# The four sums of activations move to GpSimd, the sums of weights to VectorE

## The chip, the cores and the metric

One Trainium2 chip, eight cores. Every core runs the same program on one of the eight sequences; no core waits for another. The metric is the device time in microseconds of the slowest core. Lower is better.

## The reference, cut to what matters

```
x = x + attn(layernorm(x), W)          # causal attention of one head; adds its own input once more
h = gelu(z)                            # z: two small block-diagonal products ("rails") of layernorm(x), 16384 wide
out = x + h @ w_cproj.T                # [2048, 16384] @ [16384, 1024] on each core
```

The last product is most of the work, and the change is there.

## The kernel before, in words

Each engine has a program of its own, written out by hand in order; semaphores are the only link between them. A first stage (to about 275 us) computes the attention. The second stage computes `h @ w_cproj.T` in 64 blocks: 16 units of 1024 columns of `h` each (`u`), and in each unit four blocks of rows (`Bk`, four to a unit). The loads and sums of weights are per unit, everything else per block. A block has two halves (`j`), each for two tiles of 128 rows.

A half computes a 2x2 product of tiles with seven products instead of eight. The seven are p1 to p7, and TensorE runs them in the order p1, p5, p7, p6, p3, p2, p4, each four matmuls (`t_product`, L555). They need

- the tiles A11, A21, A12, A22 of the activations `h[i]`, which ScalarE writes with two Gelus per block (L943), one block ahead: the first writes A11 and A21, the second A12 and A22;
- four sums of them: S3 = A11-A21, S1 = A21+A22 (written over A21), S2 = S1-A11, S4 = A12-S2. S1 is for p5, S3 for p7, S2 for p6, S4 for p3;
- the tiles B11, B12 (`wlo`), B21, B22 (`whi`) of the weights, and four sums of them: T1 = B12-B11, T3 = B22-B12 (written over B12), T2 = B22-T1, T4 = B21-T2.

`S2`, `S3`, `S4`, `h`, `wlo`, `whi` and `T` are there twice: a block or unit is computed while the next one is prepared.

TensorE's results lie in four PSUM banks, of which three go round. VectorE adds each from PSUM to `x_t` or `U` (`v_drain`, L736, six in a half), and the next product in that bank waits for it: p6 for the first drain, p3 for the second, p4 for the third, the next half's p1, p5 and p7 for the other three. Between the drains VectorE makes the four sums of the next block's activations, at four fixed places: S3 behind the third drain of the first half, S1, S2 and S4 behind the first, second and fourth drain of the second half (L690 to L707). ScalarE handles the bank of p2.

GpSimd, in each unit but the last, waits for the last block of the unit before, issues the eight loads of the next unit's weights (L301, L307), and makes the four sums of these weights in pieces of 128x512 (`g_diff`, L312): T1 and T3 in the second block, behind VectorE's S4 (L774), T2 and T4 in the third. The first unit's T1 and T3 are also GpSimd's, its T2 and T4 VectorE's. In the last unit GpSimd adds `U` to `x_t` as the tiles become final: three adds for each of seven tiles, then two more (`g_add_U`, L287). SyncE stores what is final behind each of these adds, and VectorE's last two drains wait for add 22 and add 23 (`g_fin`, L728, L730).

Of the kernel before, what the change touches and what calls it, by code (L numbers as in the profile page):

```python
# [10 lines left out]
ALU = mybir.AluOpType  # L11
# [4 lines left out]
NU = 16  # L16
# [5 lines left out]
def build_nc():  # L22
# [16 lines left out]
    def sem(name):  # L39
        return es.enter_context(nc.semaphore(name))  # L40
# [50 lines left out]
    def A11(i): return h[i][:, 0, :, 0, :]  # L91
    def A21(i): return h[i][:, 0, :, 1, :]
# [5 lines left out]
    def B21(i): return whi[i][:, :, 0:512]  # L98
    def B22(i): return whi[i][:, :, 512:1024]
# [15 lines left out]
    d_l2 = [sem("d_l2_%d" % q) for q in range(NT)]  # L115

    g_const, g_iota, g_mz, g_mask = sem("g_const"), sem("g_iota"), sem("g_mz"), sem("g_mask")
    g_t1, g_xl2, g_T, g_fin = sem("g_t1"), sem("g_xl2"), sem("g_T"), sem("g_fin")

    p_lnT, p_vmm, p_kmm = sem("p_lnT"), sem("p_vmm"), sem("p_kmm")  # L120
# [36 lines left out]

    def gT(u, n):  # L160
        return n if u == 0 else 4 * u - 2 + n


    def values_at(qt):
# [52 lines left out]
    def gpsimd_program(e):  # L217
        for c in range(2):
            e.dma_start(out=wv_bf[:, c, :], in_=wvT_h[c * 128:(c + 1) * 128, :]).then_inc(d_wv[c], 16)
        e.memset(ceps[:], EPS)  # L220
        e.memset(chalf[:], -0.5)
        e.memset(cneg1[:], -1.0)
        e.memset(cone[:], 1.0).then_inc(g_const, 1)
        e.iota(colc[:], pattern=[[1, 128]], channel_multiplier=0,
               allow_small_or_imprecise_dtypes=True)
        e.iota(rowi[:], pattern=[[0, 1]], channel_multiplier=1,
               allow_small_or_imprecise_dtypes=True).then_inc(g_iota, 1)
        for c in range(2, NCH):
            e.dma_start(out=wv_bf[:, c, :], in_=wvT_h[c * 128:(c + 1) * 128, :]).then_inc(d_wv[c], 16)
        e.wait_ge(v_eye, 1)  # L230
        e.memset(colc[:], 0.0).then_inc(g_mz, 1)
        e.wait_ge(g_mz, 1)
        e.affine_select(out=colc[:], in_=colc[:], pattern=[[-1, 128]], compare_op=ALU.is_ge,
                        fill=NEG, channel_multiplier=1).then_inc(g_mask, 1)
        for q in range(NT):
            e.wait_ge(a_xl, q + 1)
            e.wait_ge(a_t1s, q + 1)
            e.tensor_scalar(out=x_t[:, q, :], in0=x_t[:, q, :], scalar1=t1s[:, q:q + 1],
                            scalar2=nmr[:, q:q + 1], op0=ALU.mult, op1=ALU.add).then_inc(g_t1, 1)
            if 4 <= q < 4 + NCH:  # L240
                c = q - 4
                e.dma_start(out=wk_bf[:, c, :], in_=wkT_h[c * 128:(c + 1) * 128, :]).then_inc(d_wk, 16)
        e.wait_ge(p_vmm, NT)
        e.dma_start(out=abA[:].rearrange("p c h k -> p (c h k)"), in_=abp_h[0:128, :]).then_inc(d_ab, 16)
        e.dma_start(out=abB[:].rearrange("p c h k -> p (c h k)"), in_=abp_h[128:256, :]).then_inc(d_ab, 16)
        for q in range(NT):
            if q == 11:
                e.wait_ge(p_pv, 8)
                g_load_wlo(e, 0)
            if q == 12:  # L250
                e.wait_ge(p_smm, NT)
                g_load_whi(e, 0)
                g_T1(e, 0)
            if q == 13:
                g_T3(e, 0)
            g_norm2(e, q)
        for Bk in range(NB - 4):
            u, b = Bk // 4 + 1, Bk % 4
            if b == 0:
                if u == 1:  # L260
                    e.wait_ge(p_pv, NT)
                else:
                    e.wait_ge(p_cpz, 56 * (u - 1))
                g_load_wlo(e, u)
                g_load_whi(e, u)
            if b == 1:
                e.wait_ge(v_s4, Bk + 2)
                g_T1(e, u)
                g_T3(e, u)
            if b == 2:  # L270
                e.wait_ge(v_s4, Bk + 2)
                g_T2(e, u)
                g_T4(e, u)
        for tt in range(7):
            pi = 8 * (NU - 1) + tt
            e.wait_ge(v_cpe, 6 * pi + 4)
            g_add_U(e, x_t[:, tt + 8, 512:1024], tt)
            e.wait_ge(v_cpe, 6 * pi + 5)
            g_add_U(e, x_t[:, tt, 512:1024], tt)
            e.wait_ge(v_cpe, 6 * pi + 6)  # L280
            g_add_U(e, x_t[:, tt + 8, 0:512], tt)
        e.wait_ge(v_cpe, 6 * (8 * NU - 1) + 3)
        g_add_U(e, x_t[:, 7, 512:1024], 7)
        g_add_U(e, x_t[:, 15, 0:512], 7)
# [25 lines left out]
    def g_diff(e, out, a, b):  # L310
        for z in range(4):
            i = e.tensor_tensor(out=out[:, z, :], in0=a[:, z, :], in1=b[:, z, :], op=ALU.subtract)  # L312
        return i

    def g_T1(e, u):
        i = u % 2
        e.wait_ge(d_wlo[i], 64 * (u // 2 + 1))
        g_diff(e, T1[i], B12(i), B11(i)).then_inc(g_T, 1)

    def g_T3(e, u):  # L320
        i = u % 2
        e.wait_ge(d_whi[i], 64 * (u // 2 + 1))
        e.wait_ge(g_T, gT(u, 1))
        g_diff(e, T3(i), B22(i), B12(i)).then_inc(g_T, 1)

    def g_T2(e, u):
        i = u % 2
        g_diff(e, T2[i], B22(i), T1[i]).then_inc(g_T, 1)

    def g_T4(e, u):  # L330
        i = u % 2
        e.wait_ge(g_T, gT(u, 3))
        g_diff(e, T4[i], B21(i), T2[i]).then_inc(g_T, 1)

# [221 lines left out]
        i.then_inc(p_cpz, 1)  # L558


    def t_p1(e, Bk, j):
        u, pi = Bk // 4, 2 * Bk + j
        if pi >= 1:
            e.wait_ge(v_cpe, 6 * pi - 2)
        if j == 0:
            e.wait_ge(a_gelu, 2 * Bk + 1 if Bk else 2)
            e.wait_ge(d_wlo[u % 2], 64 * (u // 2 + 1))
        t_product(e, 0, A11(Bk % 2), B11(u % 2), j, True)


    def t_p5(e, Bk, j):
        u, pi = Bk // 4, 2 * Bk + j
        if pi >= 1:
            e.wait_ge(v_cpe, 6 * pi - 1)
        if j == 0:
            e.wait_ge(v_s1, Bk + 1)
            e.wait_ge(g_T, gT(u, 1))
        t_product(e, 1, S1(Bk % 2), T1[u % 2], j, True)


    def t_p7(e, Bk, j):
        u, pi = Bk // 4, 2 * Bk + j
        if pi >= 1:
            e.wait_ge(v_cpe, 6 * pi)
        if j == 0:
            e.wait_ge(v_s3, Bk + 1)
            e.wait_ge(g_T, gT(u, 2))
        t_product(e, 2, S3[Bk % 2], T3(u % 2), j, True)


    def t_p6(e, Bk, j):
        u, pi = Bk // 4, 2 * Bk + j
        e.wait_ge(v_cpe, 6 * pi + 1)
        if j == 0:
            e.wait_ge(v_s2, Bk + 1)
            if u == 0:
                e.wait_ge(v_T, 1)
            else:
                e.wait_ge(g_T, gT(u, 3))
        t_product(e, 0, S2[Bk % 2], T2[u % 2], j, False)  # L600


    def t_p3(e, Bk, j):
        u, pi = Bk // 4, 2 * Bk + j
        e.wait_ge(v_cpe, 6 * pi + 2)
        if j == 0:
            e.wait_ge(v_s4, Bk + 1)
            e.wait_ge(d_whi[u % 2], 64 * (u // 2 + 1))
        t_product(e, 1, S4[Bk % 2], B22(u % 2), j, False)

# [9 lines left out]
    def t_p4(e, Bk, j):  # L620
        u, pi = Bk // 4, 2 * Bk + j
        e.wait_ge(v_cpe, 6 * pi + (4 if pi == 8 * NU - 1 else 3))
        if j == 0:
            if u == 0:
                e.wait_ge(v_T, 2)
            else:
                e.wait_ge(g_T, gT(u, 4))
        t_product(e, 2, A22(Bk % 2), T4[u % 2], j, False)


    def vector_program(e):
# [49 lines left out]
        for Bk in range(NB):  # L681
            for j in range(2):
# [4 lines left out]
                v_drain(e, pi, 1, 0, x_t[:, tt, 0:512])  # L687
                if pi == 0:
                    v_attend(e, NT - 1)
                if 1 <= Bk < NB - 1 and j == 1:  # L690
                    v_S1(e, Bk + 1)
                v_drain(e, pi, 2, 1, x_t[:, tt + 8, 512:1024])
                if 1 <= Bk < NB - 1 and j == 1:
                    v_S2(e, Bk + 1)
                if Bk == 0 and j == 1:
                    v_S3(e, 1)
                e.wait_ge(v_cpe, 6 * pi + 2)
                v_drain(e, pi, 3, 2, x_t[:, tt + 8, 512:1024])
                if 1 <= Bk < NB - 1 and j == 0:
                    v_S3(e, Bk + 1)  # L700
                if pi < 8:
                    e.wait_ge(p_cpz, 7 * pi + 4)
                    e.tensor_copy(out=U[:, tt, :], in_=bank(0)).then_inc(v_cpe, 1)
                else:
                    v_drain(e, pi, 4, 0, U[:, tt, :])
                if 1 <= Bk < NB - 1 and j == 1:
                    v_S4(e, Bk + 1)  # L707
                if Bk == 0 and j == 1:
                    v_S1(e, 1)
                v_drain(e, pi, 5, 1, x_t[:, tt, 512:1024])  # L710
# [43 lines left out]
    def v_S1(e, Bk):  # L754
        i = Bk % 2
        e.wait_ge(a_gelu, 2 * Bk + 2)
        e.wait_ge(v_s3, Bk + 1)
        e.tensor_tensor(out=S1(i), in0=A21(i), in1=A22(i), op=ALU.add).then_inc(v_s1, 1)
# [224 lines left out]
```

## Time and profile before

| | |
|---|---|
| median of three runs | 1099.0 us |
| profiled execution, its time | 1099.52 us |
| its span on the slowest core | 1097.8 us |
| spans of the eight cores | 1093.2 to 1097.8 us |
| busy: TensorE, VectorE, ScalarE, GpSimd | 98%, 72%, 44%, 40% |
| granted TensorE clock, mean of the eight cores | 0.996 to 0.999 |

The times in the rows are those of the profiled execution on its slowest core, counted from the start of its span. PE is TensorE, DVE is VectorE, ACT is ScalarE and POOL is GpSimd. Instructions overlap a little with the next one of their engine, so that a row's start is at times up to 0.2 us ahead of the end of the row before; the matmuls of TensorE above all are pipelined.

### The profile page before, as it was taken

What the parts mean: (1) busy time and instruction counts of PE and PEld (TensorE: products, weight loads), DVE (VectorE), ACT (ScalarE), POOL (GpSimd) and SP (SyncE); (2) the same over time, 40 slices, a digit from 0 to 9 for tenths busy, and PEclk for the clock granted to TensorE, in tenths of its full rate; (3) what the DMA queues carried; (4) which work ended last, traced back from release to release, by engine and by line L of the source; (5) the groups of instructions that cost most, each with busy time, mean ns of one, the idle gap of its engine ahead of it and who ended that gap; (6) DMA issues with size and microseconds to landing.
All of it is one profiled execution on the core that took longest, in us unless ns stands there. A gap on an engine that the chain in (4) does not pass through costs nothing.

```text
span 1097.8 us, 17671 instructions; the slowest of 8 cores (1093.2 to 1097.8 us)
## 1 busy us (share of the span) xinstructions
PE 1078.9 (98%) x5396; PEld 471.4 (43%) x5396; DVE 785.9 (72%) x1208; ACT 478.7 (44%) x620; POOL 438.9 (40%) x461
## 2 busy tenths in 40 slices
PE   7999999999999999999999999999999999999998
PEld 4434444444444444444444444444444444444443
DVE  3730255448887877888777878788878878887876
ACT  3723332226544444444444444444444444444442
POOL 3420011043644352616262625343443526161655
PEclk9999999999999999999999999999999999999999
DMA  9954024374540505040504042231405040505034
GB/s 191 248 79 78 13 42 73 62 114 85 87 70 8 78 1 77 1 78 1 78 1 78 12 66 29 50 44 34 68 11 77 2 78 1 77 1 78 1 125 183
DMA packets 68168, 67.99 MB, mean 62 GB/s; under 512 B 44144, under 2 KB 44144, under 8 KB 67824
## 3 DMA queue, kind: packets, MB, share of 16 engines
q0 software_dynamic: 21024, 39.86, 23.4%
q1 hardware_dynamic: 47056, 27.01, 9.9%
q8 instruction: 50, 0.82, 0.3%
q14 instruction: 38, 0.31, 0.1%
HBM read 88.08 MB, written 8.39 MB: 88 GB/s over the span
## 4 chain that ended last, share of the span: by engine, by line
PE 94%; DMA 2%; issue 1%; DVE 1%; ACT 1%; POOLq 0%; POOL 0%; SPq 0%; DVEq 0%; ACTq 0%
PE PS L555 71%; PE PS L495 5%; PE PS L480 5%; PE PS L523 5%; PE PS L464 4%; PE PS L547 4%; DMA x_t<-x 1%; DMA xl_fm<-xlroll 1%; DVE negmax L802 0%; PE PS L446 0%; DVE x_t L736 0%; ACT vt L908 0%; PE PS L510 0%; POOLq L947 0%; ACT xlroll L836 0%
## 5 line engine op out<-in xcount | busy, mean ns | idle before, releaser
L736 DVE TENSOR_TENSOR x_t<-PS,x_t 128x512 f32<-128x512 f32 x640 | 439.7, 688 | 162.4 <-PE PS L555 160.1
L943 ACT ACTIVATE h<-PS 128x2048 bf16<-128x2048 f32 x128 | 240.2, 1877 | 187.3 <-PE PS L547 187.3
L555 PE MATMUL PS<-T,h 128*128 128x512 bf16 x1024 | 263.5, 380 | 0.0
L312 POOL TENSOR_TENSOR T<-wlo 128x512 bf16<-128x512 bf16 x64 | 72.4, 1158 | 293.0 <-DVE S L774 284.7
L312 POOL TENSOR_TENSOR T<-whi,T 128x512 bf16<-128x512 bf16 x120 | 139.0, 1189 | 54.8 <-DVE S L774 52.6
L904 ACT COPY x_t<-PS 128x512 f32<-128x512 f32 x128 | 74.6, 583 | 188.5 <-PE PS L555 188.5
L555 PEld LDWEIGHTS PS<-T,h 128*128 128x128 bf16 x1024 | 95.1, 98 | 120.2 <-issue 14.0
L555 PE MATMUL PS<-whi,S 128*128 128x512 bf16 x512 | 131.3, 379 | 1.3 <-DVE x_t L736 1.0
L555 PE MATMUL PS<-whi,h 128*128 128x512 bf16 x512 | 132.1, 380 | 0.2 <-ACT PS L900 0.2
L555 PE MATMUL PS<-T,S 128*128 128x512 bf16 x512 | 131.4, 379 | 0.1
L555 PE MATMUL PS<-wlo,h 128*128 128x512 bf16 x512 | 131.4, 379 | 0.0
L555 PE MATMUL PS<-wlo,S 128*128 128x512 bf16 x512 | 131.4, 379 | 0.0
L900 ACT COPY PS<-x_t 128x512 f32<-128x512 f32 x128 | 75.7, 591 | 79.9 <-DVE x_t L736 79.9
L736 DVE TENSOR_TENSOR U<-PS,U 128x512 f32<-128x512 f32 x120 | 81.7, 681 | 0.6 <-PE PS L555 0.6
L312 POOL TENSOR_TENSOR wlo<-whi,wlo 128x512 bf16<-128x512 bf16 x64 | 78.4, 1255 | 4.7 <-DMA whi<-wcT 2.2
L555 PEld LDWEIGHTS PS<-whi,S 128*128 128x128 bf16 x512 | 48.4, 97 | 65.5 <-issue 13.4
L555 PEld LDWEIGHTS PS<-T,S 128*128 128x128 bf16 x512 | 49.9, 98 | 61.2 <-issue 1.7
L555 PEld LDWEIGHTS PS<-wlo,h 128*128 128x128 bf16 x512 | 50.1, 98 | 60.4
L555 PEld LDWEIGHTS PS<-wlo,S 128*128 128x128 bf16 x512 | 50.0, 98 | 60.4 <-issue 0.2
L295 POOL TENSOR_SCALAR xlroll<-x_t,rstd,nmr 128x1024 bf16<-128x1024 f32 x15 | 18.7, 1251 | 134.1 <-ACT nmr L935 134.1
L555 PEld LDWEIGHTS PS<-whi,h 128*128 128x128 bf16 x512 | 45.0, 98 | 60.1 <-issue 14.3
L464 PE MATMUL PS<-wv_bf,xl_fm 128*128 128x512 bf16 x256 | 60.5, 393 | 6.2 <-DVE xl_fm L789 3.7
(83 smaller groups left out, 945.6 us busy)
## 6 DMA issues: line engine op xcount, KB each, us to landing
wlo<-wcT POOLq DMA_DIRECT2D x64, 256.0 KB, 7.3
whi<-wcT POOLq DMA_DIRECT2D x64, 256.0 KB, 11.5
x_t<-x SPq DMA_DIRECT2D x16, 512.0 KB, 10.5
y<-x_t SPq DMA_DIRECT2D x18, 256.0 KB, 2.1
y<-x_t SPq DMA_DIRECT2D x7, 512.0 KB, 2.7
wv_bf<-wvT POOLq DMA_DIRECT2D x8, 256.0 KB, 15.3
wk_bf<-wkT POOLq DMA_DIRECT2D x8, 256.0 KB, 8.0
abA<-abp POOLq DMA_DIRECT2D x1, 1024.0 KB, 11.2
```

Source lines behind the costliest of these rows:

```text
L295: e.tensor_scalar(out=xl2(q), in0=x_t[:, q, :], scalar1=rstd[:, q:q + 1], scalar2=nmr[:, q:q + 1], op0=ALU.mult, op1=ALU.add).then_inc(g_x ...
L312: i = e.tensor_tensor(out=out[:, z, :], in0=a[:, z, :], in1=b[:, z, :], op=ALU.subtract)
L464: i = e.matmul(PS[:, po + eh * 512: po + eh * 512 + 512], xl_fm[:, c, qt * 128:(qt + 1) * 128], wv_bf[:, c, eh * 512:(eh + 1) * 512], star ...
L480: i = e.matmul(bank(bk + kbb), wk_bf[:, c, j * 128:(j + 1) * 128], xl_fm[:, c, t0:t0 + 512], start=(c == 0), stop=(c == NCH - 1))
L495: i = e.matmul(PS[:, kb * 512: kb * 512 + wdt], xl_fm[:, c, q * 128:(q + 1) * 128], kf[:, c, kb * 512: kb * 512 + wdt], start=(c == 0), st ...
L523: i = e.matmul(bank(4 + 2 * (q % 2) + eh), PT_of(q)[:, kt, :], vt[:, kt, eh * 512:(eh + 1) * 512], start=(kt == 0), stop=(kt == q))
L547: i = e.matmul(bank(bk + zi).rearrange("p (s t) -> p s t", s=2), railw[r0:r0 + 32, cc, hh, :], rows[r0:r0 + 32], start=True, stop=True)
L555: i = e.matmul(bank(bk), A[:, z, j * 128:(j + 1) * 128], B[:, z, :], start=(first and z == 0), stop=(z == 3), skip_group_check=True)
L736: e.tensor_tensor(out=acc, in0=bank(bk), in1=acc, op=ALU.add).then_inc(v_cpe, 1)
L900: e.copy(out=bank(3), in_=x_t[:, pi % 8, 0:512]).then_inc(a_pre, 1)
L904: e.copy(out=x_t[:, pi % 8, 0:512], in_=bank(3)).then_inc(a_out, 1)
L943: e.activation(out=h[Bk % 2][:, R % 2, :, :, :].rearrange("p z s t -> p z (s t)"), in_=bank(bk, 4).rearrange("p (z k) -> p z k", k=512), f ...
```

## The change

From the third block on, GpSimd makes S3, S1, S2 and S4 of the next block (`g_sums`), each in two instructions of 128x2x256. It does so in every block, behind the loads where a unit begins, and also in the last unit: the final adds come behind all of these sums. VectorE makes the sums of weights from the second unit on (`v_weight_sums`), each in two instructions of 128x1024, at the places where the sums of activations were, in the second and third block of each unit. What the products compute is the same.

```diff
-        for Bk in range(NB - 4):
-            u, b = Bk // 4 + 1, Bk % 4
-            if b == 0:
+        for Bk in range(NB - 1):
+            if Bk % 4 == 0 and Bk < NB - 4:
+                u = Bk // 4 + 1
...
                 g_load_wlo(e, u)
                 g_load_whi(e, u)
-            if b == 1:
-                e.wait_ge(v_s4, Bk + 2)
-                g_T1(e, u)
-                g_T3(e, u)
-            if b == 2:
-                e.wait_ge(v_s4, Bk + 2)
-                g_T2(e, u)
-                g_T4(e, u)
+            if Bk >= 1:
+                g_sums(e, Bk + 1)
         for tt in range(7):
...
+    def g_sums(e, Bk):
+        i = Bk % 2
+        e.wait_ge(a_gelu, 2 * Bk + 1)
+        g_sum(e, S3[i], A11(i), A21(i), ALU.subtract).then_inc(g_s3, 1)
+        e.wait_ge(a_gelu, 2 * Bk + 2)
+        e.wait_ge(g_s3, Bk - 1)
+        g_sum(e, S1(i), A21(i), A22(i), ALU.add).then_inc(g_s1, 1)
+        e.wait_ge(g_s1, Bk - 1)
+        g_sum(e, S2[i], S1(i), A11(i), ALU.subtract).then_inc(g_s2, 1)
+        e.wait_ge(g_s2, Bk - 1)
+        g_sum(e, S4[i], A12(i), S2[i], ALU.subtract).then_inc(g_s4, 1)
+
+    def g_sum(e, out, a, b, op):
+        for z in (0, 2):
+            i = e.tensor_tensor(out=out[:, z:z + 2, :], in0=a[:, z:z + 2, :], in1=b[:, z:z + 2, :], op=op)
+        return i
...
-                if 1 <= Bk < NB - 1 and j == 1:
-                    v_S1(e, Bk + 1)
+                if j == 1:
+                    v_weight_sums(e, Bk, 1)
                 v_drain(e, pi, 2, 1, x_t[:, tt + 8, 512:1024])
...
+    def v_weight_sums(e, Bk, k):
+        u, b = Bk // 4 + 1, Bk % 4
+        if u == NU or b not in (1, 2):
+            return
+        i, z = u % 2, 2 * (k % 2)
...
+        n = e.tensor_tensor(out=out[:, z:z + 2, :], in0=x0[:, z:z + 2, :], in1=x1[:, z:z + 2, :],
+                            op=ALU.subtract)
+        if k % 2 == 1:
+            n.then_inc(v_T, 1)
```

On GpSimd before, two units in a row; the numbers behind a name are those of its buffer (`T_0`, `S_0` and `wlo_83` are the first of two). L301 and L307 are the loads, L312 the sums of weights:

```order
L301 DMA wlo_84<-wcT 128x1024 x4
L307 DMA whi_86<-wcT 128x1024 x4
L312 TENSOR_TENSOR T_1_88<-wlo_84 128x512 x4
L312 TENSOR_TENSOR wlo_84<-whi_86,wlo_84 128x512 x4
L312 TENSOR_TENSOR T_1_90<-whi_86,T_1_88 128x512 x4
L312 TENSOR_TENSOR T_1_92<-whi_86,T_1_90 128x512 x4
```

GpSimd now, at the same place, with the sums of the block before the unit and of its first block (L336 is `g_sum`):

```order
L336 TENSOR_TENSOR S_0_97<-h_93 128x512 x2
L336 TENSOR_TENSOR h_93<-h_93 128x2x256 x2
L336 TENSOR_TENSOR S_0_95<-h_93 128x512 x2
L336 TENSOR_TENSOR S_0_99<-h_93,S_0_95 128x512 x2
L296 DMA wlo_84<-wcT 128x1024 x4
L302 DMA whi_86<-wcT 128x1024 x4
L336 TENSOR_TENSOR S_1_98<-h_94 128x512 x2
L336 TENSOR_TENSOR h_94<-h_94 128x2x256 x2
L336 TENSOR_TENSOR S_1_96<-h_94 128x512 x2
L336 TENSOR_TENSOR S_1_100<-h_94,S_1_96 128x512 x2
```

The loads have come between two blocks' sums, and sixteen pieces of weight sums for each unit have given way to eight halves in every block.

On GpSimd at the end of the program, before (the last sums of weights and the 23 final adds):

```order
L307 DMA whi_86<-wcT 128x1024 x4
L312 TENSOR_TENSOR T_1_88<-wlo_84 128x512 x4
L312 TENSOR_TENSOR wlo_84<-whi_86,wlo_84 128x512 x4
L312 TENSOR_TENSOR T_1_90<-whi_86,T_1_88 128x512 x4
L312 TENSOR_TENSOR T_1_92<-whi_86,T_1_90 128x512 x4
L287 TENSOR_TENSOR x_t<-x_t,U 128x512 x23
```

and now, with the sums of the last block (L282 is `g_add_U`):

```order
L336 TENSOR_TENSOR S_1_98<-h_94 128x512 x2
L336 TENSOR_TENSOR h_94<-h_94 128x2x256 x2
L336 TENSOR_TENSOR S_1_96<-h_94 128x512 x2
L336 TENSOR_TENSOR S_1_100<-h_94,S_1_96 128x512 x2
L282 TENSOR_TENSOR x_t<-x_t,U 128x512 x23
```

The adds stood behind the sums of weights, which end a unit before the last; they now stand behind S4 of the last block.

On VectorE in the second block of a unit, before (from S3 on; L736 are the drains):

```order
L752 TENSOR_TENSOR S_0_97<-h_93 128x1024
L736 TENSOR_TENSOR U<-PS,U 128x512
L736 TENSOR_TENSOR x_t<-PS,x_t 128x512 x3
L758 TENSOR_TENSOR h_93<-h_93 128x4x256
L736 TENSOR_TENSOR x_t<-PS,x_t 128x512
L765 TENSOR_TENSOR S_0_95<-h_93 128x1024
L736 TENSOR_TENSOR x_t<-PS,x_t 128x512
L736 TENSOR_TENSOR U<-PS,U 128x512
L774 TENSOR_TENSOR S_0_99<-h_93,S_0_95 128x1024
```

and now (L747 are the drains, L777 the half-sums of weights; the third and fourth are T3 over B12):

```order
L777 TENSOR_TENSOR T_1_88<-wlo_84 128x1024
L747 TENSOR_TENSOR U<-PS,U 128x512
L747 TENSOR_TENSOR x_t<-PS,x_t 128x512 x3
L777 TENSOR_TENSOR T_1_88<-wlo_84 128x1024
L747 TENSOR_TENSOR x_t<-PS,x_t 128x512
L777 TENSOR_TENSOR wlo_84<-whi_86,wlo_84 128x2x512
L747 TENSOR_TENSOR x_t<-PS,x_t 128x512
L747 TENSOR_TENSOR U<-PS,U 128x512
L777 TENSOR_TENSOR wlo_84<-whi_86,wlo_84 128x2x512
```

Each sum of activations has a half-sum of weights in its place; the drains stand as they stood. In the first and fourth block of a unit nothing stands there now.

## Rows read from the trace of the kernel before

**Rows 1.** The page, part 1: busy us, share of the span, instructions.
```profile
PE 1078.9 (98%) x5396; PEld 471.4 (43%) x5396; DVE 785.9 (72%) x1208; ACT 478.7 (44%) x620; POOL 438.9 (40%) x461
```
**Rows 2.** Timeline of TensorE from one block's p1: start us, us.
```profile
508.70 1.03 PE L555 MATMUL PS<-wlo,h 128*128 128x512 bf16 x4
...
509.99 1.04 PE L555 MATMUL PS<-T,h 128*128 128x512 bf16 x4
...
523.00 1.04 PE L555 MATMUL PS<-T,h 128*128 128x512 bf16 x4
...
525.60 1.03 PE L555 MATMUL PS<-whi,S 128*128 128x512 bf16 x4
```
**Rows 3.** Timeline of VectorE, the same block: S3, S1, a drain, S2.
```profile
512.61 0.87 DVE L752 TENSOR_TENSOR S<-h 128x1024 bf16<-128x1024 bf16 x1
...
517.36 1.02 DVE L758 TENSOR_TENSOR h<-h 128x1024 bf16<-128x1024 bf16 x1
518.30 0.68 DVE L736 TENSOR_TENSOR x_t<-PS,x_t 128x512 f32<-128x512 f32 x1
518.90 0.67 DVE L765 TENSOR_TENSOR S<-h 128x1024 bf16<-128x1024 bf16 x1
```
**Rows 4.** Timeline of ScalarE, the same block: its second Gelu.
```profile
514.11 1.88 ACT L943 ACTIVATE h<-PS 128x2048 bf16<-128x2048 f32 x1 [1.52 <-PE PS L547]
```
**Rows 5.** Timelines of ScalarE and GpSimd near 233 us: one waits for the other.
```profile
232.48 0.29 ACT L935 ACTIVATE nmr<-negmean,rstd 128x1 f32<-128x1 f32 x1
...
233.01 1.19 POOL L295 TENSOR_SCALAR xlroll<-x_t,rstd,nmr 128x1024 bf16<-128x1024 f32 x1 [8.60 <-ACT nmr L935]
```
**Rows 6.** Line L312: duration ns min/median/max, first and last start.
```profile
L312 POOL TENSOR_TENSOR T<-wlo x64: 1142/1149/1602, 242.4 to 1018.1; 128x512 bf16<-128x512 bf16 x64
```
**Rows 7.** Timeline of GpSimd: T1, T3, and eight loads issued.
```profile
495.34 4.50 POOL L312 TENSOR_TENSOR T<-wlo 128x512 bf16<-128x512 bf16 x4 [20.50 <-DVE S L774]
499.98 4.76 POOL L312 TENSOR_TENSOR wlo<-whi,wlo 128x512 bf16<-128x512 bf16 x4
...
522.42 2.17 POOL L301 DMA_DIRECT2D wlo<-wcT  x4 [4.59 <-PE PS L555]
524.55 2.16 POOL L307 DMA_DIRECT2D whi<-wcT  x4
```
**Rows 8.** Timelines of GpSimd and VectorE where their sums meet.
```profile
515.56 2.27 POOL L312 TENSOR_TENSOR T<-whi,T 128x512 bf16<-128x512 bf16 x2
...
615.50 2.89 POOL L312 TENSOR_TENSOR T<-whi,T 128x512 bf16<-128x512 bf16 x2
616.70 0.68 DVE L752 TENSOR_TENSOR S<-h 128x1024 bf16<-128x1024 bf16 x1
...
759.48 2.71 POOL L312 TENSOR_TENSOR wlo<-whi,wlo 128x512 bf16<-128x512 bf16 x2
759.51 1.67 DVE L752 TENSOR_TENSOR S<-h 128x1024 bf16<-128x1024 bf16 x1
```
**Rows 9.** Timelines of VectorE and TensorE in the last unit: S1, p6, p3.
```profile
1063.05 1.18 DVE L758 TENSOR_TENSOR h<-h 128x1024 bf16<-128x1024 bf16 x1
...
1063.90 1.03 PE L555 MATMUL PS<-T,S 128*128 128x512 bf16 x4
1064.98 1.02 PE L555 MATMUL PS<-whi,S 128*128 128x512 bf16 x4
```
**Rows 10.** Timelines of the end: first and last final adds, last Gelu, last drain.
```profile
1046.80 3.72 POOL L287 TENSOR_TENSOR x_t<-x_t,U 128x512 f32<-128x512 f32 x3 [9.57 <-DVE U L736]
...
1072.98 1.88 ACT L943 ACTIVATE h<-PS 128x2048 bf16<-128x2048 f32 x1 [1.52 <-PE PS L547]
...
1090.72 2.94 POOL L287 TENSOR_TENSOR x_t<-x_t,U 128x512 f32<-128x512 f32 x2 [1.55 <-DVE U L736]
...
1093.84 0.69 DVE L736 TENSOR_TENSOR x_t<-PS,x_t 128x512 f32<-128x512 f32 x1 [0.30 <-POOL x_t L287]
```
**Rows 11.** The page, part 6: loads of weights, KB each, us to landing.
```profile
whi<-wcT POOLq DMA_DIRECT2D x64, 256.0 KB, 11.5
```

More of the change, by code:

```diff
@@ L117, in build_nc @@
     g_const, g_iota, g_mz, g_mask = sem("g_const"), sem("g_iota"), sem("g_mz"), sem("g_mask")
+    g_s1, g_s2, g_s3, g_s4 = sem("g_s1"), sem("g_s2"), sem("g_s3"), sem("g_s4")
     g_t1, g_xl2, g_T, g_fin = sem("g_t1"), sem("g_xl2"), sem("g_T"), sem("g_fin")
@@ L156, in build_nc, with vT @@
     NP = 10
-    def gT(u, n):
-        return n if u == 0 else 4 * u - 2 + n
+    def vT(u, n):
+        return 4 * u - 2 + n
     def values_at(qt):
@@ L322, in g_T3 @@
         e.wait_ge(d_whi[i], 64 * (u // 2 + 1))
-        e.wait_ge(g_T, gT(u, 1))
+        e.wait_ge(g_T, 1)
         g_diff(e, T3(i), B22(i), B12(i)).then_inc(g_T, 1)
[L326 to L333, printed above, removed]
+    def g_sums(e, Bk):
[13 more added lines that the diff above has]
+        return i
     def tensor_program(e):
@@ L558, in t_product, with t_wait_sum @@
         i.then_inc(p_cpz, 1)
+    def t_wait_sum(e, of_vector, of_gpsimd, Bk):
+        if Bk < 2:
+            e.wait_ge(of_vector, Bk + 1)
+        else:
+            e.wait_ge(of_gpsimd, Bk - 1)
     def t_p1(e, Bk, j):
@@ L575, in t_p5 @@
         if j == 0:
-            e.wait_ge(v_s1, Bk + 1)
-            e.wait_ge(g_T, gT(u, 1))
+            t_wait_sum(e, v_s1, g_s1, Bk)
+            if u == 0:
+                e.wait_ge(g_T, 1)
+            else:
+                e.wait_ge(v_T, vT(u, 1))
         t_product(e, 1, S1(Bk % 2), T1[u % 2], j, True)
@@ L585, in t_p7 @@
         if j == 0:
-            e.wait_ge(v_s3, Bk + 1)
-            e.wait_ge(g_T, gT(u, 2))
+            t_wait_sum(e, v_s3, g_s3, Bk)
+            if u == 0:
+                e.wait_ge(g_T, 2)
+            else:
+                e.wait_ge(v_T, vT(u, 2))
         t_product(e, 2, S3[Bk % 2], T3(u % 2), j, True)
@@ L594, in t_p6 @@
         if j == 0:
[L595 to L599, printed above, removed]
+            t_wait_sum(e, v_s2, g_s2, Bk)
+            e.wait_ge(v_T, 1 if u == 0 else vT(u, 3))
         t_product(e, 0, S2[Bk % 2], T2[u % 2], j, False)
@@ L606, in t_p3 @@
         if j == 0:
-            e.wait_ge(v_s4, Bk + 1)
+            t_wait_sum(e, v_s4, g_s4, Bk)
             e.wait_ge(d_whi[u % 2], 64 * (u // 2 + 1))
@@ L623, in t_p4 @@
         if j == 0:
[L624 to L627, printed above, removed]
+            e.wait_ge(v_T, 2 if u == 0 else vT(u, 4))
         t_product(e, 2, A22(Bk % 2), T4[u % 2], j, False)
@@ L689, in vector_program @@
                     v_attend(e, NT - 1)
-                if 1 <= Bk < NB - 1 and j == 1:
-                    v_S1(e, Bk + 1)
+                if j == 1:
+                    v_weight_sums(e, Bk, 1)
                 v_drain(e, pi, 2, 1, x_t[:, tt + 8, 512:1024])
-                if 1 <= Bk < NB - 1 and j == 1:
-                    v_S2(e, Bk + 1)
+                if j == 1:
+                    v_weight_sums(e, Bk, 2)
                 if Bk == 0 and j == 1:
@@ L698, in vector_program @@
                 v_drain(e, pi, 3, 2, x_t[:, tt + 8, 512:1024])
-                if 1 <= Bk < NB - 1 and j == 0:
-                    v_S3(e, Bk + 1)
+                if j == 0:
+                    v_weight_sums(e, Bk, 0)
                 if pi < 8:
@@ L705, in vector_program @@
                     v_drain(e, pi, 4, 0, U[:, tt, :])
-                if 1 <= Bk < NB - 1 and j == 1:
-                    v_S4(e, Bk + 1)
+                if j == 1:
+                    v_weight_sums(e, Bk, 3)
                 if Bk == 0 and j == 1:
@@ L745, in v_T4 @@
         e.tensor_tensor(out=T4[0][:], in0=B21(0), in1=T2[0][:], op=ALU.subtract).then_inc(v_T, 1)
+    def v_weight_sums(e, Bk, k):
[3 more added lines that the diff above has]
+        i, z = u % 2, 2 * (k % 2)
+        if b == 1 and k < 2:
+            e.wait_ge(d_wlo[i], 64 * (u // 2 + 1))
+            out, x0, x1 = T1[i], B12(i), B11(i)
+        elif b == 1:
+            e.wait_ge(d_whi[i], 64 * (u // 2 + 1))
+            e.wait_ge(v_T, vT(u, 1))
+            out, x0, x1 = T3(i), B22(i), B12(i)
+        elif k < 2:
+            e.wait_ge(v_T, vT(u, 1))
+            out, x0, x1 = T2[i], B22(i), T1[i]
+        else:
+            e.wait_ge(v_T, vT(u, 3))
+            out, x0, x1 = T4[i], B21(i), T2[i]
+        n = e.tensor_tensor(out=out[:, z:z + 2, :], in0=x0[:, z:z + 2, :], in1=x1[:, z:z + 2, :],
+                            op=ALU.subtract)
+        if k % 2 == 1:
+            n.then_inc(v_T, 1)
     def v_S3(e, Bk):
```

## The prediction

> **What bounds the kernel now.** I read the share of busy time first, then one block of the second stage on each engine, then the end of the program. TensorE is busy for 98% of the span [rows 1]; no other engine passes 72%. Time taken off VectorE or GpSimd is therefore worth nothing in itself, and the change can only matter where it makes TensorE wait, or in the last stretch, where TensorE has finished. Inside a block TensorE starts one product (four matmuls) every 0.87 us: from 523.00 to 525.60 are three products [rows 2]. Their starts need the sums: counted from a block's start (508.70), the next block's p5 at 14.30 needs S1 and its p3 at 16.90 needs S4 [rows 2]. A block takes 13.01 us (p5 to p5, 523.00-509.99), and 12.95 without the 0.06 that is found below. VectorE's places are tied to TensorE as well: its sum after the first drain of the second half starts at 517.36, and it is followed at once by the drain for which p3 waits [rows 3].
>
> **The price of a GpSimd sum.** A 128x512 bf16 subtraction has a median of 1.15 us [rows 6]. Four in a row took 4.50 us [rows 7], so they start every (4.50-1.15)/3 = 1.12 us. A sum in halves takes 1.12+1.15 = 2.27 us, and one that needs the sum before it starts 0.14 us after that one's end (499.98 against 495.34+4.50) [rows 7]. After ScalarE, with two waits, GpSimd started 0.24 us later (233.01 against 232.48+0.29) [rows 5]. The new sums read two pieces of 256 where these read one of 512; no row has that form. I take 1.15 us, the row nearest in type and size, and keep up to 1.27 us (the float32 add, from 1046.80: three in 3.72 us is 1.27+2x1.225) as the other end [rows 10]. That it could be cheaper than one piece has no reason.
>
> **Do the sums come in time?** The second Gelu ends at 514.11+1.88 = 515.99 [rows 4], 7.29 into the block. S1, S2 and S4 follow: 0.24+3x2.27+2x0.14 = 7.33, so S4 is ready at 14.62, against 16.90. S3 needs only the first Gelu and has its place before that. In the first block of a unit the loads stand in front: S4 of the block before ends 14.62-12.95 = 1.67 into it, the eight loads take 524.55+2.16-522.42 = 4.29 us [rows 7], and S3, S1, S2, S4 take 4x2.27+3x0.14 = 9.50, with 0.2 for two waits. That ends at 15.7. TensorE needs it some 0.3 us ahead of 16.90. About 0.9 us is left, 0.06 us for each of the 14 halves in the chain: enough at 1.15 us, not at 1.27. Cost taken: nothing; cover: that 0.9 us. The loads themselves are all issued by 1.67+0.14+4.29 = 6.1, about 1 us later than before, and land 11.5 us after that [rows 11], 4.6 into the next block. VectorE asks for the last of them at 518.90-508.70 = 10.2 and for the first four, issued by 4.0, at 512.61-508.70 = 3.9 (they are there by 2.5) [rows 3]. Nothing is lost there. The four sums that leave VectorE in every block save no time either, as TensorE set the pace of those blocks.
>
> **Where VectorE and GpSimd meet.** When VectorE's sum of two SBUF tiles starts during a GpSimd sum, it does not share: it ends 0.55 us after GpSimd's instruction. At 517.36 it took 1.02 us, to 518.38, while GpSimd's pair ended at 515.56+2.27 = 517.83; started 0.03 us behind GpSimd (759.51 against 759.48) it took 1.67 us, and the GpSimd instruction behind it ended at 762.19, 1.01 us after it. When GpSimd came about 0.1 us behind (615.50+1.15+0.14 = 616.79 against 616.70), VectorE kept its 0.68 us [rows 8]. The Trainium skill (SBUF — State Buffer, "Who interferes with whom") states this as an exclusive lock: a VectorE instruction with two SBUF inputs and a GpSimd one that reads SBUF exclude each other for a whole instruction, and the first to start wins. The trace agrees with it in the 1.67 and 0.68 us above; by a rule that split the bandwidth evenly neither would stand.
>
> Today GpSimd computes in pieces of two blocks in four and meets VectorE there once or twice. After the change, in the second and third block of each of 15 units, four VectorE half-sums of weights stand in the places of S3, S1, S2, S4, and GpSimd is at its sums nearly all the time. The place that counts is the one at 517.36. GpSimd starts S1 at 515.99+0.24 = 516.23 and its second half at 517.35: **0.01 to 0.02 us ahead of VectorE**. By the nearest row (0.03 us ahead, 1.67 us) GpSimd wins. Then VectorE's half-sum ends at 517.35+1.15+0.55 = 519.05, after 1.69 us. What that costs TensorE is read in the last unit, where S1 took 1.18 us: p3 started 1064.98-1063.90 = 1.08 us after p6 instead of 0.87, 0.21 us late [rows 9]. So all above 0.97 us is paid: 1.69-0.97 = 0.72 us, in 30 blocks **21.6 us**. The other three places have room. In S3's place a half-sum from 512.61 may last 2 us: p1 of the second half, seven products ahead of the next block's at 521.65, starts at 515.6, and one drain of 0.7 lies between. The one behind p3's drain starts at 519.05-0.08+0.60 = 519.57 (drains overlap and follow as at 518.30 and 518.90 [rows 3]), is held until GpSimd's S2 half (ending 519.05+1.01 = 520.06) is through, ends at 520.61, and its drain is done at 521.2, 0.3 us before p4 wants it. GpSimd is held 0.4 to 0.5 us at each meeting; S4 is then ready about 15.9 into a block, before 16.90. I take off 1 us for what such meetings cost in the same blocks before.
>
> **The end.** GpSimd's 23 final adds stood behind the sums of weights, and began in the first block of the last unit (1046.80) [rows 10]. Now they stand behind S4 of the last block, whose second Gelu ends at 1072.98+1.88 = 1074.86. S1, S2, S4 take 7.33: 1082.2. The adds start every 1.225 us: 22x1.225+1.27 = 28.2, with 0.14 ahead and 0.45 for the one that meets VectorE (1090.72: 2.94 for two) [rows 10], so the last ends at 1111.0 instead of 1093.66. TensorE has finished by then; VectorE's last two drains wait for adds 22 and 23 (1093.84 follows 1093.66). Less 0.6 us for meetings that the last unit no longer has, the end moves by **16.7 us**; what comes behind the last add, 1097.8-1093.66 = 4.1 us, stays. The stores follow the adds, and would be bunched into these 28 us; I add nothing for it.
>
> **The sum.** The profiled execution took 1099.52 us for a span of 1097.8; the median of the runs is 1099.0. 1099.5+16.7+21.6-1.0 = 1136.8 against the profiled one, 0.5 less against the median: **1136 us**, 3.4% more. Within 2% (1077 to 1121) a measurement of this kernel hardly tells from no change.
>
> **Rivals.** (1) *VectorE wins the meeting at 517.36.* It decides within 0.03 us: if GpSimd's split halves cost a few hundredths more, or the winner is settled later than the recorded start, VectorE goes first, keeps 0.68 us, and p3 is on time. The next meetings fall otherwise (the fourth ends about 522.28, its drain at 522.9, p5 0.1 us late): 0.1x30 = 3 us. 1099.0+16.7+3-1 = **1118 us**, not slower by 2%. For it: no margin in the race; against it: the one row at 0.03 us. Chance 0.27; the forecast has 0.42. (2) *A second collision.* In the forecast's walk GpSimd's S4 would start at 520.61+1.01+0.14 = 521.76, VectorE's fourth half-sum at 521.73. If GpSimd takes that too, VectorE ends at 521.76+1.70 = 523.46, its drain at 524.07, and p5 (523.00, moved to 523.66) starts at 524.2: 0.55 us more in 30 blocks, **1152 us**. Against it, VectorE is there first. Chance 0.15. (3) *The pieces make GpSimd slow.* At 1.27 us for each half the chain at the start of a unit is 14x0.11 = 1.5 us longer, 0.9 of it covered: 0.65 us in 15 units, 10 us, with VectorE winning the race: 1118+10+1 = **1129 us**. Chance 0.12. The Trainium skill (GPSIMD Engine Reference, "Performance pitfalls for Q7 kernels") puts 102 cycles on each small read command; if each piece were one, an estimate from that is 0.17 us for a half with two inputs, and the sum would be about 1142 us. No row of this trace shows it.
>
> **How the numbers follow.** The rest, 0.04, is for what I have not seen. Downwards the range takes in rival 1 with nothing lost in the blocks (1099.0+16.7-1 = 1115), and rival 3. Upwards it goes to 1150, as the second collision may come in some blocks and not in others; rival 2 in full and half of the rest, 0.17, are left out. The range is 1115 to 1150. Slower by over 2%: the forecast, rival 2 and most of rival 3, 0.66. Within 2%: rival 1 and some of the rest, 0.32. Faster: 0.02, as 12.95 us of products in a block leave nothing to gain.
>
> **What would show it.** GpSimd's 23 adds in one run of about 28 us behind the last S4, and TensorE idle from some 20 us before the end: the end's term. In the second and third blocks, a weight half-sum of about 1.7 us in the place after the first drain of the second half, and blocks of 13.7 us beside 12.95 in the first and fourth: the meeting. Half-sums of 0.68 us there and blocks of 13.05: rival 1. Blocks of 14.2: rival 2. GpSimd's halves over 1.2 us where no VectorE sum is near, and TensorE waiting for S4 in the first block of a unit: rival 3. The prediction is wrong altogether if adds and sums of GpSimd interleave, or if stores land so late that they set the end.

## The result and the profile after

The changed kernel takes 1146.3 us (median) against 1098.9: a ratio of 1.0426 with a 95% interval of 1.0413 to 1.044. It is 47 us slower; 1136 was forecast, in a range of 1115 to 1150. The profiled execution took 1145.69 us, for a span of 1144.0 on its slowest core. Some executions of several kernels here ran in a slower state, with a lower granted clock on the cores of one die; the medians count them, the ratios and their intervals leave them out.

The starts of the rails' matmuls (TensorE makes a block's rails one block ahead) mark the blocks, so the span can be cut into four stretches on any core (us; the slowest core of each kernel):

| | until the second block | second block | the 60 blocks from the third on | the last two and the end |
|---|---|---|---|---|
| before | 274.6 | 13.5 | 780.4 | 29.3 |
| changed | 273.6 | 26.0 | 797.3 | 47.1 |

The first column moves by over 4 us from core to core in both kernels, and says nothing. The other three each hold one loss: 12.5, 16.9 and 17.8 us on this core. Over the other seven cores of the changed kernel the second block took 22.2 to 24.5, the third column 797.3 or 797.4 and the last 45.7 to 46.1, so that their losses are 9 to 11, 17 and 16.5 us.

The page of the changed kernel, part 1, answers to [rows 1]: TensorE's share fell from 98% to 95%, GpSimd's rose from 40% to 67%, and VectorE's busy time hardly changed.

```profile
PE 1082.8 (95%) x5396; PEld 470.6 (41%) x5396; DVE 780.1 (68%) x1080; ACT 479.0 (42%) x620; POOL 768.5 (67%) x717
```

**The blocks.** The second block of a later unit, which answers to [rows 2], [rows 3] and [rows 8], from the timelines of VectorE, GpSimd and TensorE (start us, us; an x2 is both halves of a sum):

```profile
501.67 1.34 DVE L777 TENSOR_TENSOR T<-wlo 128x1024 bf16<-128x1024 bf16 x1
...
506.41 1.65 DVE L777 TENSOR_TENSOR T<-wlo 128x1024 bf16<-128x1024 bf16 x1
507.99 0.68 DVE L747 TENSOR_TENSOR x_t<-PS,x_t 128x512 f32<-128x512 f32 x1
508.59 1.04 DVE L777 TENSOR_TENSOR wlo<-whi,wlo 128x1024 bf16<-128x1024 bf16 x1
...
510.74 0.68 DVE L777 TENSOR_TENSOR wlo<-whi,wlo 128x1024 bf16<-128x1024 bf16 x1
...
505.25 2.26 POOL L336 TENSOR_TENSOR h<-h 128x512 bf16<-128x512 bf16 x2 [1.23 <-ACT h L978]
507.66 2.98 POOL L336 TENSOR_TENSOR S<-h 128x512 bf16<-128x512 bf16 x2
510.78 2.77 POOL L336 TENSOR_TENSOR S<-h,S 128x512 bf16<-128x512 bf16 x2
...
499.05 1.04 PE L559 MATMUL PS<-T,h 128*128 128x512 bf16 x4
...
507.26 1.03 PE L559 MATMUL PS<-T,S 128*128 128x512 bf16 x4
508.81 1.02 PE L559 MATMUL PS<-whi,S 128*128 128x512 bf16 x4 [0.52 <-DVE x_t L747]
...
512.68 1.04 PE L559 MATMUL PS<-T,h 128*128 128x512 bf16 x4
```

GpSimd's S1 runs from 505.25 to 507.51; its second half began about 506.36. VectorE's half-sum came at 506.41, 0.05 us behind, and took 1.65 us: it ended 0.55 us after S1. Its drain ran from 507.99, and p3 started at 508.81, 1.55 us after p6 instead of 0.87. The block took 512.68-499.05 = 13.63 us. At 510.74 the fourth half-sum was 0.04 us ahead of S4, and kept its 0.68 us; there GpSimd was held (2.77 us for the pair instead of 2.27). The blocks from the third on take 12.95 us each, except 29 of 13.64: one in the first unit, two in each of the next fourteen (one of these took 0.3 us more).

That one block does wait for S4. In its unit GpSimd's issue of the loads paused for 1.55 us behind the first of them, S4 ended at 978.06+2.27 = 980.33, and p3 started 1.18 us after p6, 0.25 us behind that end; in the other units S4 is done 1.5 us before p3 starts. From the timelines of GpSimd and TensorE:

```profile
964.98 0.58 POOL L296 DMA_DIRECT2D wlo<-wcT  x1
967.10 1.58 POOL L296 DMA_DIRECT2D wlo<-wcT  x3 [1.55 <-issue]
...
978.06 2.27 POOL L336 TENSOR_TENSOR S<-h,S 128x512 bf16<-128x512 bf16 x2
...
979.40 1.03 PE L559 MATMUL PS<-T,S 128*128 128x512 bf16 x4
980.58 1.02 PE L559 MATMUL PS<-whi,S 128*128 128x512 bf16 x4 [0.16 <-issue]
```

The pause stands in the same unit on every core of every kernel here, the one before included, where no block was long by it. What GpSimd does in it stays open.

That no half-sum is long by itself is seen in line L777's durations (ns, min/median/max), whose shortest are those that met no GpSimd sum:

```profile
L777 DVE TENSOR_TENSOR T<-whi,T x60: 673/1188/1652, 302.6 to 1056.5; 128x1024 bf16<-128x1024 bf16 x60
L777 DVE TENSOR_TENSOR T<-wlo x30: 681/1452/1654, 287.6 to 1038.5; 128x1024 bf16<-128x1024 bf16 x30
```

**The end**, from the timelines of GpSimd, VectorE and TensorE; it answers to [rows 10]:

```profile
1110.84 28.15 POOL L282 TENSOR_TENSOR x_t<-x_t,U 128x512 f32<-128x512 f32 x23
...
1119.76 19.79 DVE L737 TENSOR_TENSOR x_t<-x_t,U 128x512 f32<-128x512 f32 x1
1139.47 1.27 DVE L747 TENSOR_TENSOR x_t<-PS,x_t 128x512 f32<-128x512 f32 x2
...
1120.42 1.03 PE L559 MATMUL PS<-T,h 128*128 128x512 bf16 x4
```

The 23 adds are one run of 28.15 us behind the last S4; TensorE's last product starts 18.6 us before they end. VectorE's own add of two SBUF tiles is the surprise: on this core it took 19.79 us, until GpSimd had nothing left. On the other seven it took 1.5 us. This made the end 1.2 us longer here than there.

**The second block**, which the forecast counted as one of its 30 blocks like any other, from the timelines of VectorE, GpSimd and TensorE:

```profile
276.26 0.69 DVE L747 TENSOR_TENSOR x_t<-PS,x_t 128x512 f32<-128x512 f32 x1 [0.17 <-DVE x_t L747]
287.57 1.56 DVE L777 TENSOR_TENSOR T<-wlo 128x1024 bf16<-128x1024 bf16 x1 [10.62 <-DMA wlo<-wcT]
289.06 0.68 DVE L714 COPY U<-PS 128x512 f32<-128x512 f32 x1
...
275.90 2.20 POOL L296 DMA_DIRECT2D wlo<-wcT  x4
278.07 2.15 POOL L302 DMA_DIRECT2D whi<-wcT  x4
...
279.27 1.03 PE L559 MATMUL PS<-T,h 128*128 128x512 bf16 x4
289.88 1.86 PE L559 MATMUL PS<-wlo,h 128*128 128x512 bf16 x4 [9.59 <-DVE U L714]
291.54 1.91 PE L559 MATMUL PS<-T,h 128*128 128x512 bf16 x4
```

The second unit's loads are issued only when the attention is done, at 275.90, and VectorE asks for the first of them at 276.9. It waits 10.62 us, the drain of `U` stands behind it, and TensorE is idle for 9.59 us. Then the clock has fallen: products take twice their time, and in the window from 290 to 296 us the granted clock (the last but two of the columns) was 0.54 of 2.4 GHz, near the lower of its two levels (1.2 GHz).

```profile
290.00:296.00 6.00, 6.00 (x16) 2.11 (x15) 4.20 (x7) 0.59 (x1) 0.15 (x1) 0.54 0.36 69
```

The same wait was in the trace of the kernel before, on GpSimd, for which nobody waited (from the list of waits: us in total, times, longest):

```profile
POOL T L312 <- DMA wlo<-wcT: 8.3, 1, 8.3
```

### The profile page after: what moved, and what is told of

The parts are those of the page before. It is cut to its first block, busy times and chain, and to the rows that moved or that the text cites. A ratio compares the mean times of both kernels' runs of the same rounds, so it can differ in the third digit from the quotient of the medians.

```text
span 1144.0 us, 17859 instructions; the slowest of 8 cores (1134.6 to 1144.0 us)
## 1 busy us (share of the span) xinstructions
PE 1082.8 (95%) x5396; PEld 470.6 (41%) x5396; DVE 780.1 (68%) x1080; ACT 479.0 (42%) x620; POOL 768.5 (67%) x717
## 4 chain that ended last, share of the span: by engine, by line
PE 81%; issue 7%; DVE 4%; DMA 4%; POOL 2%; ACT 1%; DVEq 0%; POOLq 0%; ACTq 0%; SPq 0%
PE PS L559 60%; PE PS L499 5%; PE PS L468 4%; PE PS L527 4%; PE PS L551 4%; PE PS L484 3%; DVE x_t L747 2%; DMA abB<-abp 1%; POOL x_t L282 1%; DMA wv_bf<-wvT 1%; DMA wlo<-wcT 1%; DMA x_t<-x 1%; DVE T L777 1%; DVE negmax L837 0%; PE PS L450 0%
## 5 line engine op out<-in xcount | busy, mean ns | idle before, releaser
L747 DVE TENSOR_TENSOR x_t<-PS,x_t 128x512 f32<-128x512 f32 x640 | 435.0, 687 | 194.2 <-PE PS L559 193.5
L336 POOL TENSOR_TENSOR S<-h 128x512 bf16<-128x512 bf16 x248 | 316.1, 1300 | 81.9 <-ACT h L978 73.0
L336 POOL TENSOR_TENSOR h<-h 128x512 bf16<-128x512 bf16 x124 | 140.5, 1154 | 68.0 <-ACT h L978 65.8
L336 POOL TENSOR_TENSOR S<-h,S 128x512 bf16<-128x512 bf16 x124 | 155.5, 1274 | 8.9
L747 DVE TENSOR_TENSOR U<-PS,U 128x512 f32<-128x512 f32 x120 | 82.1, 684 | 11.4 <-PE PS L559 11.4
L777 DVE TENSOR_TENSOR T<-whi,T 128x1024 bf16<-128x1024 bf16 x60 | 70.4, 1174 | 0.0
```

Of the source, the lines that this page charges most:

```text
L336: i = e.tensor_tensor(out=out[:, z:z + 2, :], in0=a[:, z:z + 2, :], in1=b[:, z:z + 2, :], op=op)
L747: e.tensor_tensor(out=acc, in0=bank(bk), in1=acc, op=ALU.add).then_inc(v_cpe, 1)
L777: n = e.tensor_tensor(out=out[:, z:z + 2, :], in0=x0[:, z:z + 2, :], in1=x1[:, z:z + 2, :], op=ALU.subtract)
```

## The experiments

Theory: three separate losses, as in the table. First rival: GpSimd's greater load, or the lateness of its sums, is behind all of it. Second: each is a symptom that moves elsewhere when it is taken away. Ratios are against runs of the kernel before on the same chip, whose median there was 1101.0 us for the first four and 1100.2 for the other three.

**The end alone.** VectorE makes the sums of the last three blocks:

```diff
-        for Bk in range(NB - 1):
-            if Bk % 4 == 0 and Bk < NB - 4:
+        for Bk in range(NB - 4):
+            if Bk % 4 == 0:
...
+                if NB - 4 <= Bk < NB - 1 and j == 1:
+                    v_S1(e, Bk + 1)
```

> The changed kernel, but VectorE makes the sums of the last three blocks again, at their old places, so that GpSimd's final adds begin in the first block of the last unit as before. Theory (three separate losses: the end 16.5 us, the meetings 17, the first unit's wait 9 to 12.5): only the end goes, about 1146.3-16.5 = 1130 us, and what follows the last block's second rails is 29.3 us again, not 45.9. Rival (the bunched stores, not the place of the adds, set the end, or the tail is paid anyway): within 3 us of 1146.

Measured: 1130.9 us, ratio 1.0271 (1.0255 to 1.0286). The last stretch was 29.4 to 30.0 us on all cores, the 60 blocks took 797.7 to 797.9 (some 0.4 more, as VectorE's S1 meets the adds in the last unit again), and the second block 20.9 to 26.1. GpSimd's timeline, with its first and last adds:

```profile
1071.38 2.26 POOL L339 TENSOR_TENSOR S<-h,S 128x512 bf16<-128x512 bf16 x2
1077.35 2.50 POOL L285 TENSOR_TENSOR x_t<-x_t,U 128x512 f32<-128x512 f32 x2 [3.71 <-DVE U L758]
...
1121.52 2.94 POOL L285 TENSOR_TENSOR x_t<-x_t,U 128x512 f32<-128x512 f32 x2 [1.56 <-DVE U L758]
```

The adds begin in the first block of the last unit and wait for VectorE's drains again. The end's loss is theirs, and but for the 0.4 us nothing else moved.

**The first unit alone.** The second unit's sums of weights come one block later:

```diff
         u, b = Bk // 4 + 1, Bk % 4
+        b -= 1 if u == 1 else 0
         if u == NU or b not in (1, 2):
```

> The changed kernel, but the weights of the second unit are summed in the third and fourth block instead of the second and third; all other units as they are. Theory: VectorE's 8 to 11 us of waiting for the first weight loads and TensorE's slower matmuls behind it go, 1146.3-11 = 1135 us (1133 to 1137), and the second block takes about 13.5 us again. Rival (the loads are late because GpSimd's new work holds them up, so the wait moves along): over 1143.

Measured: 1136.1 us, ratio 1.0318 (1.0293 to 1.0342). The second block took 13.49 us on all eight cores, as before; the rest of the table is that of the changed kernel (798.0, with one held block more, and 45.8 to 46.0). From VectorE's timeline, the first half-sum of the second unit's weights no longer waits, and the second is held like every other one in that place:

```profile
290.63 1.34 DVE L778 TENSOR_TENSOR T<-wlo 128x1024 bf16<-128x1024 bf16 x1
...
295.38 1.65 DVE L778 TENSOR_TENSOR T<-wlo 128x1024 bf16<-128x1024 bf16 x1
```

The loss goes and doesn't come back later: GpSimd's loads are as late as ever, but the engine on which TensorE depends doesn't ask for them yet.

**The place in front of p3's drain alone.** Eight half-sums over three blocks:

```diff
-        if u == NU or b not in (1, 2):
+        if u == NU or b == 0:
             return
...
+        if k == 1:
+            return
+        n = 3 * (b - 1) + max(k - 1, 0)
+        if n > 7:
+            return
```

> The changed kernel, but no half-sum of weights stands in the place after the first drain of the second half, in front of the drain for which p3 waits: the eight halves are spread over three blocks of each unit, at the other three places. The second unit's first half still waits for its loads in the second block. Theory (TensorE pays only for that place): the 0.68 us in 28 blocks go, and the other places cost nothing though VectorE is held there up to 1.6 us: 1146.3-19 = 1127 us, all blocks at 12.95. Rival (every meeting costs, or GpSimd's sums are late): 1140 or more.

Measured: 1127.1 us, ratio 1.0235 (1.0218 to 1.0251). The 60 blocks took 777.5 to 777.6 us on all cores instead of 797.3, and every one of them 12.95 but the one behind GpSimd's pause (13.3). The second block (23.3 to 25.7) and the end (45.8 to 46.3) were as in the changed kernel. From the timelines of VectorE and TensorE, the second half of a block:

```profile
503.20 0.79 DVE L782 TENSOR_TENSOR T<-wlo 128x1024 bf16<-128x1024 bf16 x1
...
505.12 1.55 DVE L782 TENSOR_TENSOR wlo<-whi,wlo 128x1024 bf16<-128x1024 bf16 x1
506.59 1.88 DVE L747 TENSOR_TENSOR x_t<-PS,x_t 128x512 f32<-128x512 f32 x3
...
503.19 1.03 PE L559 MATMUL PS<-T,S 128*128 128x512 bf16 x4
504.05 1.03 PE L559 MATMUL PS<-whi,S 128*128 128x512 bf16 x4
```

VectorE is still held, here for 1.55 us behind the fourth drain, and nobody pays: p3 follows p6 by 0.86 us. GpSimd does the same work as in the changed kernel, so its load is not the cause.

**The winner of the meeting.** Two memsets of one column ahead of each S1 on GpSimd:

```diff
         e.wait_ge(a_gelu, 2 * Bk + 2)
+        for c in range(2):
+            e.memset(pad[:, 4 * i + c:4 * i + c + 1], 0.0)
         e.wait_ge(g_s3, Bk - 1)
```

> The changed kernel with two small memsets on GpSimd ahead of each S1, which put S1's second half some 0.2 us later, behind the start of VectorE's half-sum. More work for GpSimd, nothing less for anyone. Theory (the first to start holds the other): VectorE keeps 0.68 us in that place, p3 is on time, and the blocks take about 13.05 instead of 13.64 us: 1146.3-0.58x28 = 1130 us. Rival (GpSimd's amount of work is what costs): 1146 or more.

Measured: 1136.1 us, ratio 1.0318 (1.0303 to 1.0334): by the ratios (1.0426-1.0318)x1099 = 12 us faster than the changed kernel, where 16 were expected; the 60 blocks took 786.2 to 787.2 us. From the timelines of VectorE, GpSimd and TensorE, in the third and at the end of the second block of one unit:

```profile
520.37 0.68 DVE L780 TENSOR_TENSOR T<-whi,T 128x1024 bf16<-128x1024 bf16 x1
...
519.12 0.13 POOL L329 MEMSET pad<- 128x1 f32 x2 [1.62 <-ACT h L981]
519.26 2.80 POOL L339 TENSOR_TENSOR h<-h 128x512 bf16<-128x512 bf16 x2
...
510.50 1.55 DVE L780 TENSOR_TENSOR wlo<-whi,wlo 128x1024 bf16<-128x1024 bf16 x1
511.98 1.87 DVE L750 TENSOR_TENSOR x_t<-PS,x_t 128x512 f32<-128x512 f32 x3
...
513.01 1.02 PE L562 MATMUL PS<-T,h 128*128 128x512 bf16 x4 [0.42 <-DVE x_t L750]
```

VectorE now keeps 0.68 us in the place that counts, in 28 of 30 blocks, and S1 is held instead (2.80 for 2.27). With more work on GpSimd the kernel is faster, which the first rival can't explain. What the expectation missed is the fourth place: there VectorE is held for 1.55 us, as rival 1 of the prediction had it, but p5 follows that drain's end (511.98+0.68 = 512.66) by 0.35 us, where rival 1 had 0.2 (the drain done at 522.9, p5 0.1 behind its 523.00). So 0.28 us a block are paid there instead of 0.1: 28 blocks take 13.23 to 13.44 us, and one, in which GpSimd won the place after all, takes 13.97.

**The end by itself, on the kernel before.** One wait ahead of the final adds:

```diff
+        e.wait_ge(v_s4, NB)
         for tt in range(7):
```

> The kernel before with one wait more: GpSimd begins its 23 final adds only when VectorE's S4 of the last block is done. Nothing else is moved. Theory (the adds in one run behind the last S4 are the whole of the end's loss): S4 of the last block is done about 1.7 us earlier than GpSimd's in the changed kernel, so 16.5-1.7 = 14.8 us, a ratio of 1.0135. Rival (the loss at the end needs GpSimd's sums in the last unit too): under 1.005.

Measured: 1115.2 us, ratio 1.0127 (1.0100 to 1.0154). The last stretch took 43.8 to 44.2 us instead of 29.3. GpSimd's timeline:

```profile
1080.08 28.61 POOL L288 TENSOR_TENSOR x_t<-x_t,U 128x512 f32<-128x512 f32 x23 [42.33 <-DVE S L775]
```

The order of the adds alone costs what the changed kernel loses at its end, but for some 2 us: GpSimd's S4 of the last block ends 2.4 us later in the block than VectorE's does here.

**The three edits together.** The last three blocks' sums on VectorE, three places in three blocks, and the second unit's weights a block later, at all four places:

```diff
+        if u == 1:
+            n = 4 * (b - 2) + k
+        elif k == 1:
+            return
+        else:
+            n = 3 * (b - 1) + max(k - 1, 0)
```

> The changed kernel with the three edits together: the sums of the last three blocks on VectorE, the second unit's weights summed a block later, and no half-sum in the place in front of p3's drain except in the second unit. Theory (the three losses add and there is no fourth): the time of before within 0.3%, a ratio of 0.997 to 1.002; blocks at 12.95 us but for the third and fourth (13.64) and the last unit (13.17). Rival (a fourth loss that the three hide, such as the loads behind GpSimd's sums): a ratio above 1.004.

Measured: 1101.7 us (1098.8 for the fastest), ratio 0.9999 (0.9983 to 1.0015). The third and fourth block took 13.66 and 13.64, the last two of the 60 blocks 13.17, the one behind GpSimd's pause 13.27, all the others 12.95. There is no fourth loss that the interval of 0.15% would show.

**Four places.** The half-sum in front of p3's drain moves behind the fifth drain of the first half, in the last unit S1, S2 and S4 move behind the second, fourth and fifth drain of the second half:

```diff
-                if j == 1:
-                    v_weight_sums(e, Bk, 1)
                 v_drain(e, pi, 2, 1, x_t[:, tt + 8, 512:1024])
...
                 v_drain(e, pi, 5, 1, x_t[:, tt, 512:1024])
+                if j == 0:
+                    v_weight_sums(e, Bk, 1)
```

> As the one with the three edits, but the half-sums of weights have a place behind the fifth drain of the first half, where VectorE waits for p4 anyway, in place of the one in front of p3's drain, in two blocks of each unit; and in the last unit VectorE's S1, S2, S4 stand one drain later, so that no sum stands in front of p3's drain there. Theory (only that place is paid, and VectorE may be held for 1.6 us elsewhere): all blocks from the third on at 12.95 us where the kernel before has 13.0 on average, 2 to 3 us less in 64 blocks, a ratio of 0.997 to 0.999. Rival (the new place or the later sums cost as much): 1.000 or more.

Measured: 1098.7 us against 1100.2, ratio 0.9976 (0.9961 to 0.9992): a quarter of a per cent under the kernel before, with an interval that leaves out 1. The 60 blocks took 777.5 us on every core, where the kernel before took 779.4 to 780.4, and all took 12.95 but the one behind the pause. From VectorE's timeline, the half-sums of one block:

```profile
500.10 1.34 DVE L789 TENSOR_TENSOR T<-whi,T 128x1024 bf16<-128x1024 bf16 x1
...
502.57 0.67 DVE L789 TENSOR_TENSOR T<-whi,T 128x1024 bf16<-128x1024 bf16 x1
...
505.71 0.79 DVE L789 TENSOR_TENSOR T<-whi,T 128x1024 bf16<-128x1024 bf16 x1
...
507.63 1.55 DVE L789 TENSOR_TENSOR T<-whi,T 128x1024 bf16<-128x1024 bf16 x1
```

## Why the prediction came out as it did

- **The bound** was read rightly: TensorE sets the pace, and relief for VectorE brought nothing. All 47 us are waits of TensorE, its slower products after the longest of them, or time behind its last product.
- **The price of a GpSimd sum.** 1.15 us was taken; line L336 has medians of 1.154 to 1.159. Two pieces of 256 cost what one of 512 does. Rival 3 falls with it, and so does the estimate of 0.17 us more from the Trainium skill (GPSIMD Engine Reference, "Performance pitfalls for Q7 kernels"): a row of an access pattern was no read command of its own here. The sums behind the loads came in time in every unit but one; there a pause of 1.55 us in the issue, which the forecast's row of loads (4.29 us) did not have, used up the cover and cost 0.3 us.
- **The loads: the step that failed.** "Nothing is lost there" was worked out on a unit in the middle, where the loads are issued a block ahead. In the first unit they are issued when the attention ends, one microsecond before VectorE asks. The change put the wait for them, 8.3 us on GpSimd before, in front of the drains. It cost 9 to 12.5 us; on the slowest core 9.6 of the 12.5 are idle time, and the other 2.9 fit the slower products behind it (granted clock 0.54). The experiment on the first unit shows it.
- **The meetings.** The walk held at each place: 1.65 us where 1.69 was worked out, 1.04 in the next, 0.68 in the fourth, and VectorE ahead there by 0.04 us, so that rival 2 didn't come. The size was off: 29 blocks at 0.68 are 19.8 us, not 21.6, and the kernel before had already lost 3 us in the same 60 blocks (780.4 against 777.0, 60 blocks of 12.95), where I took off 1.0 here and 0.6 at the end. The net is 17 instead of 20.
- **Rival 1** describes what the memsets brought about. It was not the case in the changed kernel: GpSimd was 0.05 us ahead, on the side of the row by which the forecast chose (0.03). The walk had 0.01 to 0.02 us, and with the memsets GpSimd lost the place at 0.002 ahead, so that it came out on the right side is in part luck. The price of 3 us was too low; with the memsets the 60 blocks took 9 to 10 us over 777.
- **The end**: 17.3 forecast without the 0.6 us, which belong to the 60 blocks; 16.5 measured on seven cores. On the slowest core VectorE's held add made it 17.8.
- **The sum**: on the slowest core 12.5 us missing for the loads, 3 too many in the meetings, 0.5 too few at the end, and 1.0 less in the first column make up the 9 us between the forecast (37.3 us over the span before, 1135.1) and the span of 1144.0. That 1146 still lies in the range is luck: its room above 1136 was meant for a second collision, which came in no block, and the wait for the loads took it up.

## What to carry to other kernels

When work moves between engines, walk the first and the last turn of the loop as well as a steady one: two of the three losses here were in them, and the waits list of the kernel before already named the one that was missed, on an engine for which nobody waited. A sum on VectorE with two SBUF inputs that starts during one on GpSimd was held by about 1 us here; TensorE paid only for what went beyond the room before the product that waits for the next drain. So put it where VectorE has idle time behind it, never right in front of the drain that TensorE wants next. Who wins a meeting can hang on hundredths of a microsecond, and so can 10 us.

## What the runs showed of the hardware that was not expected

- The handing over between VectorE and GpSimd can fail for long. VectorE's last add of two SBUF tiles normally went in behind the GpSimd add in progress, in 1.5 us. On one core of the changed kernel it also let the 15 adds behind that one pass and took 19.79 us, and on one core of the run with the memsets 19.82 us. In both it had started 0.27 to 0.34 us behind a GpSimd add, hardly otherwise than on the cores where it took 1.5 (0.29 to 0.35). What decides was not found. The Trainium skill (SBUF — State Buffer, "Who interferes with whom") has the loser wait for the instruction that holds the port; these two waited for all that were queued.
- The start that wins is sharp. In the place that counts GpSimd's second half of S1 started 0.047 to 0.059 us ahead of VectorE in 28 blocks of each core of the changed kernel, and won every time; with the memsets it started between 0.002 us ahead and 0.010 us behind in 27 blocks of each core, and lost every time. In one more block there it was 0.073 to 0.084 us ahead, and won.
